# A reordered head of an attention and expert kernel: the first sequence's chain first on all engines

**Trace summary.** The page is one execution under the profiler, slowest core; times in us unless marked ns, Lnnn a source line. Parts: engine busy times, 40 slices in busy tenths (PEclk is TensorE's granted clock), DMA queues, the critical chain, the costliest instruction groups (busy, mean ns, idle before and its releaser), DMA issues.

```text
span 349.9 us, 7138 instructions
## 1 busy us (share of the span) xinstructions
PE 286.0 (82%) x2187; PEld 255.4 (73%) x2187; DVE 256.8 (73%) x992; ACT 189.3 (54%) x453; POOL 208.6 (60%) x229
## 2 busy tenths in 40 slices
PE   1967889798989899898569999999999999995000
PEld 1846658687878787774348999999999999995000
DVE  6859858968888869897795687777677677776331
ACT  3652355737474746543424777777777777773000
POOL 4000047537777777777777777577777777666300
PEclk9999989989999989999998999999999999999555
DMA  6689999904241412222243122233332383317999
GB/s 186 204 297 413 359 302 283 264 21 153 65 135 48 137 48 85 88 72 79 78 108 76 37 57 63 74 103 95 101 108 75 99 324 106 90 38 275 304 400 289
DMA packets 56165, 53.69 MB, mean 153 GB/s; under 512 B 6254, under 2 KB 50600, under 8 KB 55104
## 3 DMA queue, kind: packets, MB, share of 16 engines
q1 hardware_dynamic: 35648, 34.21, 30.0%
q0 software_dynamic: 8704, 11.07, 10.0%
q10 hardware_dynamic: 11776, 7.96, 8.3%
HBM read 23.31 MB, written 34.12 MB: 164 GB/s over the span
## 4 chain that ended last, share of the span: by engine, by line
PE 69%; DVE 16%; DMA 6%; issue 3%; ACT 3%; SPq 1%; POOL 0%; POOLq 0%; DVEq 0%; ACTq 0%
PE bank L779 33%; PE bank L617 4%; PE bank L635 4%; PE bank L572 3%; PE bank L598 3%; PE bank L579 3%; DVE top_idx L1181 3%; DMA shares<-yo,row_tokens 3%; PE bank L787 3%; PE bank L823 3%; DMA pair_late<-shares 2%; PE bank L681 2%; PE bank L669 2%; PE bank L625 2%; PE bank L556 2%
## 5 line engine op out<-in xcount | busy, mean ns | idle before, releaser
L509 POOL DMA_INDIRECT places<-xs,spot x128 | 125.7, 982 | 87.9 <-issue 84.8
L529 POOL DMA_INDIRECT shares<-yo,row_tokens x80 | 78.8, 985 | 30.0 <-issue 18.0
L1423 DVE SCALAR_TENSOR_TENSOR hid_lo<-bank,hid_hi 128x512 fp32r<-128x512 f32 x80 | 55.3, 692 | 22.4 <-ACT hid_hi L1004 21.3
L1004 ACT ACTIVATE hid_hi<-bank 128x512 fp32r<-128x512 f32 x80 | 47.8, 598 | 19.5 <-PE bank L779 14.7
L779 PE MATMUL bank<-rt_hi,w_hi 128*128 128x256 f32 x160 | 48.9, 306 | 0.0
L779 PE MATMUL bank<-hid_hi,w_hi 128*128 128x256 f32 x160 | 48.4, 303 | 0.0
L779 PE MATMUL bank<-rt_hi,w_lo 128*128 128x256 f32 x160 | 45.4, 284 | 0.0
L779 PE MATMUL bank<-rt_lo,w_hi 128*128 128x256 f32 x160 | 45.4, 284 | 0.0
L779 PE MATMUL bank<-hid_hi,w_lo 128*128 128x256 f32 x160 | 45.2, 283 | 0.0
L779 PE MATMUL bank<-hid_lo,w_hi 128*128 128x256 f32 x160 | 45.2, 283 | 0.0
L779 PEld LDWEIGHTS bank<-rt_hi,w_hi 128*128 128x128 f32 x160 | 30.7, 192 | 0.3 <-issue 0.3
(11 more groups left out here) (170 smaller groups left out, 628.2 us busy)
## 6 DMA issues: line engine op xcount, KB each, us to landing
places<-empty SPq DMA_DIRECT2D x8, 765.0 KB, 10.1
xs<-in_L_attn_x_dram SPq DMA_DIRECT2D x8, 512.0 KB, 5.0
shares<-zeros SPq DMA_DIRECT2D x8, 512.0 KB
shares<-xs SPq DMA_DIRECT2D x8, 512.0 KB
pair_early<-shares SPq DMA_DIRECT2D x4, 1024.0 KB, 5.1
out_dram<-xs ACTq DMA_DIRECT2D x8, 512.0 KB, 10.6
pair_late<-shares SPq DMA_DIRECT2D x4, 1024.0 KB, 7.4
rows<-places ACTq DMA_DIRECT2D x24, 153.0 KB, 2.2
```

The costliest lines, as they stand in the source:

```text
L509: g.indirect_dma_start(out=places, out_offset=bass.IndirectOffsetOnAxis(ap=spot[:, b.n, k, t:t + 1], axis=0), in_=xs[:, b.n, t, :], in_off ...
L529: g.indirect_dma_start(out=shares, out_offset=bass.IndirectOffsetOnAxis(ap=row_tokens[:, c % KEPT, k:k + 1], axis=0), in_=yo[:, c % KEPT, ...
L1004: f(hid_hl[0][:, v, 2 * h:2 * h + 2, :].rearrange("p i n -> p (i n)"), bank[2 + 2 * v + h][:], ACT.Relu).then_inc(h_hi_ready, 1)
L1423: v.scalar_tensor_tensor(out=lo, in0=bank[2 + 2 * w + h][:], scalar=0.0, in1=hi.bitcast(F32), op0=ALU.max, op1=ALU.subtract).then_inc(h_lo ...
```

**Timings so far.**

- median of 3 runs: 350.87 us (350.03 to 351.82)
- profiled execution, its own time: 351.57 us
- its span in the profile: 349.9 us
- TensorE (PE) busy: 286.0 us, 82%
- VectorE (DVE) busy: 256.8 us, 73%
- ScalarE (ACT) busy: 189.3 us, 54%
- GpSimd (POOL) busy: 208.6 us, 60%
- mean granted TensorE clock: 0.945 of full speed
- 30 to 40 us: PE, DVE, ACT busy: 8.49, 8.25, 3.91 us of 10
- 40 to 50 us: PE, DVE, ACT busy: 7.97, 5.73, 3.10 us of 10

**Computes.**

```python
def attn(x, w_qkv, w_out):            # x: (8, 1024, 128), already normalised
    q, k, v = split(x @ w_qkv.T)      # 16 heads of 8
    q, k = elu(q) + 1, elu(k) + 1
    kv = einsum('bhsd,bhse->bhde', k, v)
    out = einsum('bhsd,bhde->bhse', q, kv)
    out = out / maximum(einsum('bhsd,bhd->bhs', q, k.sum(axis=2)), 1e-6)[..., None]
    return out @ w_out.T
x = x + attn(layernorm(x), w_qkv, w_out)
h = layernorm(x)                      # 8192 tokens in one list
weights = softmax(h @ W_router.T + b_router)
top_vals, top_idx = top_k(weights, 2)
# each expert takes its first 1280 tokens in order: relu(h @ w1[e]) @ w2[e], times the weight
x = x + scatter_add(expert outputs)
```

**Modification.** The head of every engine is reordered. Sequence 0's instructions are issued first, and the second sequence's k and q come behind its routing, while VectorE chooses. So that they need not wait for each other's buffers, the two halves of k and q of sequence 1 lie in four banks, and the second half of o of sequence 0 in the banks of k and q. The first normalisation gives VectorE five tiles and ScalarE three (before four each). The copy of the weights comes behind it and is read from other banks. The statistics of sequences 3 to 5 leave the head, and those of 3 to 7 are made in steps 2 to 5. The loads of sequences 3 to 7 are issued behind the stores of the blank places. The 22 transposes that keep TensorE running ahead of the head become 12, the four clock matmuls ahead of `positions` go, and the six of step 2 write to another bank.

```diff
-HEAD_WARM = (14, 8)
+HEAD_WARM = (8, 4)
@@ banks
-            return b_o0 if c == 1 and isinstance(s.n, int) and s.n == 0 else b_k
+            return b_o0 if c == 1 and isinstance(s.n, int) and s.n <= 1 else b_k
+        def q_bank(s, c):
+            return b_o1 if c == 1 and isinstance(s.n, int) and s.n == 1 else b_q
+        def own_banks(s, c):
+            return c == 1 and isinstance(s.n, int) and s.n == 0
+        def o_banks(s, c):
+            return [b_k, b_q] if own_banks(s, c) else o_bank
@@ loads (SyncE)
             load_x(Seq.fixed(1))
-            with sp.Fori(1, NB // 2) as i:
-                for u in range(2):
-                    load_x(Seq(i * 2 + u, u, i))
+            load_x(Seq.fixed(2))
             sp.wait_ge(empty_set, 2)
             for e in range(E):
                 sp.dma_start(blank_v[e], empty[:].rearrange("p t c -> p (t c)")).then_inc(empty_stored, ON_QUEUE)
+            for n in range(3, NB):
+                load_x(Seq.fixed(n))
@@ TensorE
             pe.wait_ge(const_done, 8)
+            for k in range(HEAD_WARM[0]):
+                turn(b_o1[:, 0:P], ident[:], ident[:])
             pe.wait_ge(w_in, 3 * ON_QUEUE)
@@ head() of TensorE
                 turn_x(a, 0)
                 turn_x(a, 1)
+                pe.wait_ge(w_kept, 1)
                 make_k(a, 0)
                 make_k(a, 1)
+                mm(b_y[:, 0:E], ones_f[:], wr_raw_t[:], start=True, stop=True).then_inc(wr_summed, 1)
                 make_q(a, 0)
                 make_g(a, 0)
+                make_g(a, 1)
                 make_q(a, 1)
-                make_g(a, 1)
-                turn_x(b, 0)
-                keep_clock(6, b_o1)
                 turn_g(a)
-                turn_x(b, 1)
                 make_kv(a)
                 make_o(a, 0)
-                make_k(b, 0)
                 make_o(a, 1)
                 turn_o(a, 0)
                 make_y(a, 0)
-                make_k(b, 1)
                 turn_o(a, 1)
+                turn_x(b, 0)
                 make_y(a, 1)
                 turn_x1(a, 0)
-                make_q(b, 0)
                 turn_x1(a, 1)
                 route(a, 0)
                 route(a, 1)
+                make_k(b, 0)
+                turn_x(b, 1)
+                make_q(b, 0)
+                make_k(b, 1)
+                make_q(b, 1)
+                positions(a)
                 make_g(b, 0)
-                make_q(b, 1)
                 make_g(b, 1)
-                keep_clock(4, b_o1)
-                positions(a)
@@ head() of ScalarE
-                rough_root(a.shift(1 - AHEAD))
                 exp_k(a, 0)
                 exp_k(a, 1)
-                first_norm(b, 0)
+                rough_root(a.shift(1 - AHEAD))
                 exp_q(a, 0)
-                exp_q(a, 1)
-                keep_xt(b, 0)
-                first_norm(b, 1)
                 keep_g(a)
                 keep_gt(a)
+                exp_q(a, 1)
+                first_norm(b, 0)
+                first_norm(b, 1)
+                keep_ot(a, 0)
+                keep_ot(a, 1)
+                keep_xt(b, 0)
+                keep_x1t(a, 0)
+                keep_x1t(a, 1)
+                rough_root(a)
                 keep_xt(b, 1)
                 exp_k(b, 0)
...
@@ head() of VectorE
                 spread(a.shift(-AHEAD))
-                keep_weights()
                 newton(a.shift(-AHEAD))
                 half_norm()
+                keep_weights()
                 first_stats(1)
                 spread(a.shift(1 - AHEAD))
-                newton(a.shift(1 - AHEAD))
-                centre_router()
                 phi_k(a, 0)
                 phi_k(a, 1)
+                newton(a.shift(1 - AHEAD))
+                phi_q(a, 0)
+                centre_router()
                 first_stats(2)
-                phi_q(a, 0)
+                mask_kv(a)
                 phi_q(a, 1)
-                first_stats(3)
-                mask_kv(a)
-                first_stats(4)
                 normalise_o(a, 0)
-                first_stats(5)
-                phi_k(b, 0)
                 normalise_o(a, 1)
                 residual(a, 0)
-                phi_k(b, 1)
                 residual(a, 1)
                 spread(a)
-                phi_q(b, 0)
                 newton(a)
                 choose(a)
+                weigh(a)
+                phi_k(b, 0)
+                find_places(a)
+                phi_k(b, 1)
+                phi_q(b, 0)
                 phi_q(b, 1)
-                weigh(a)
-                find_places(a)
@@ step() of VectorE
                 do(normalise_o, 1, 0)
-                if t == 2:
-                    first_stats(6)
                 do(weigh, 2, first=1)
...
                 do(find_places, 2, first=1)
                 if t == 2:
-                    first_stats(7)
+                    first_stats(3)
+                    first_stats(4)
+                elif t <= 5:
+                    first_stats(t + 2)
```

More of the change, by code:

```diff
@@ L543, in _ @@
             pe.wait_ge(const_done, 8)
+            for k in range(HEAD_WARM[0]):
+                turn(b_o1[:, 0:P], ident[:], ident[:])
             pe.wait_ge(w_in, 3 * ON_QUEUE)
-            turn(b_t0[:, 3 * P:4 * P], w_raw[:, 3, :], ident[:])
+            turn(b_g[:, 3 * P:4 * P], w_raw[:, 3, :], ident[:])
             pe.wait_ge(lift_set, 1)
@@ L548, in _ @@
             for c in range(3):
-                turn(b_t0[:, c * P:(c + 1) * P], w_up[:, c, :], ident[:])
-            turn(b_t1[:, 0:E], wr_raw[:], ident[0:E, 0:E]).then_inc(w_turned, 1)
+                turn(b_g[:, c * P:(c + 1) * P], w_up[:, c, :], ident[:])
+            turn(b_o0[:, 0:E], wr_raw[:], ident[0:E, 0:E]).then_inc(w_turned, 1)
             def turn_x(s, c):
                 pe.wait_ge(xn_ready, s.n * CH + (c + 1))
+                if isinstance(s.n, int) and s.n == 0 and c == 0:
+                    pe.wait_ge(half_normed, 1)
+                if isinstance(s.n, int) and s.n == 1:
+                    if c == 0:
+                        pe.wait_ge(ot_ready[0], 1)
+                    else:
+                        pe.wait_ge(x1t_ready[1], 1)
                 wait(pe, x1t_ready[c], s.n - 1)
@@ L563, in make_k @@
                     wait(pe, phik_ready, s.n * CH + c)
+                if isinstance(s.n, int) and s.n == 1 and c == 0:
+                    pe.wait_ge(o_ready, CH)
                 for k in range(TC):
@@ L570, in make_q @@
                 pe.wait_ge(xt_ready[c], s.n + 1)
-                wait(pe, phiq_ready, s.n * CH + c)
-                mm(b_q[:], w_t[:, 0, :], xt[:, c, :], start=True, stop=True).then_inc(q_made, 1)
+                if q_bank(s, c) is b_q:
+                    wait(pe, phiq_ready, s.n * CH + c)
+                mm(q_bank(s, c)[:], w_t[:, 0, :], xt[:, c, :], start=True, stop=True).then_inc(q_made, 1)
             def make_g(s, c):
@@ L595, in make_o @@
                 pe.wait_ge(phiq_ready, s.n * CH + (c + 1))
-                wait(pe, o_ready, s.n * CH + c)
+                if isinstance(s.n, int) and s.n == 1 and c == 0:
+                    pe.wait_ge(phiq_ready, 2 * CH)
+                if not own_banks(s, c):
+                    wait(pe, o_ready, s.n * CH + c)
                 for k in range(TC):
-                    ins = mm(o_bank[k // 2][:, (k % 2) * 256:(k % 2) * 256 + ON],
+                    ins = mm(o_banks(s, c)[k // 2][:, (k % 2) * 256:(k % 2) * 256 + ON],
                              phiqt[:, s.u, c, k * P:(k + 1) * P], kvn[:], start=True, stop=True)
@@ L603, in turn_o @@
                 pe.wait_ge(o_ready, s.n * CH + (c + 1))
-                wait(pe, xt_ready[c], s.n + 2, NB)
+                if isinstance(s.n, int) and s.n == 0:
+                    pe.wait_ge(xt_ready[c], 1)
+                else:
+                    wait(pe, xt_ready[c], s.n + 2, NB)
                 wait(pe, x1t_ready[c], s.n)
@@ L613, in make_y @@
                     wait(pe, places_read, s.n)
+                    pe.wait_ge(wr_centred, 1)
                 else:
@@ L623, in turn_x1 @@
                 wait(pe, ot_ready[c], s.n + 1)
+                if isinstance(s.n, int) and s.n == 0 and c == 0:
+                    pe.wait_ge(xt_ready[0], 2)
                 for k in range(TC):
@@ L729, in step @@
                 if t in COLD:
-                    keep_clock(6, b_o1)
+                    keep_clock(6, b_t0)
                 do(make_o, 1, 0)
@@ L764, in step @@
                     centre_w1(6)
[L766 to L769, removed]
             for k in range(HEAD_WARM[1]):
@@ L837, in first_norm @@
                 elif isinstance(s.n, int) and s.n == 0:
-                    act.wait_ge(half_normed, 1)
+                    act.wait_ge(half_normed, 2)
                     act.sem_inc(xn_ready, 1)
                     return
-                for j in range(c * TC, (c + 1) * TC):
+                for j in range(c * TC, (c + 1) * TC - (1 if isinstance(s.n, int) and s.n == 0 else 0)):
```

(29 more changed lines are left out.)

**After the run.** Change in run time: -0.71%.

The changed kernel takes 348.87 us (median of 19 runs, 347.32 to 353.57) against 351.73 us of the kernel before in the same series (348.83 to 354.68): a ratio of 0.9929, 95% interval 0.9909 to 0.995. The profiled execution takes 349.92 us, with a span of 347.8 us. Each ratio in this document compares means over the runs in the fast state (in the experiments without the profiled run), so it is not the quotient of the medians beside it, which is 0.992 here.

A forecast was written before the change was run, and what follows sets the result against it. The head was taken as bound by dependences across engines, the later steps by TensorE. From 350.9 us, 7.5 us came off for an earlier step 2 and 0.3 us was added for statistics: near 343.6 us, range 340.5 to 347.5.

The forecast's parts named there:

- The predicted sum: Whole kernel: step 2 starts 7.5 us earlier, 0.3 us charged for later statistics, 350.9 us becoming near 343.6 us.
- statistics in the steps are nearly free: Steps 3 to 5: statistics 5, 6 and 7, 1.63 us each, fit VectorE's waits for y matmuls; 0.3 us charged in all.
- The account of what leaves the first chain: Head, VectorE: 4.9 us statistics, 2.0 phi_k and phi_q, 1.0 weight copy and followers; ScalarE and TensorE hold-ups 3 more.
- the three statistics that leave the head: Head, VectorE: three statistics of 1.63 us each leave the first sequence's chain, 4.9 us in all.
- the 11 us forecast: Head: the first sequence's choosing starts near 28.5 us instead of 39.30, 11 us earlier.
- The second sequence's work behind the choosing: Between choosing and step 2: phi_k, phi_q, make_g, copies, make_kv and six clock matmuls give back 3.5 us.
- GpSimd's sends: GpSimd: 128 sends, 47.1 to 217.5 us almost back to back, start with the first places and move forward too.
- The late clock stretches: Later steps, TensorE: five slow stretches from shorter warm-up and idling would take the 8 us away, giving 351 us.

**Where the prediction held and where it failed.**

The prediction was 343.6 us, 7.3 us below the time before (its terms add to 343.7 us); measured was a gain of 2.9 us (351.73 to 348.87 us).

**The main cause of the small gain is that TensorE ran the head at its slower rate, and that step 2 then waited for statistics.** The predicted sum put the second sequence's output matmuls, which start step 2, 7.5 us earlier. In the changed kernel they start at 45.55 us instead of 48.45: 2.9 us. With only a longer warm-up, 14 transposes ahead of the weights and 10 behind them instead of 8 and 4, they start at 40.84 us. In these two executions the 4.7 us between them are TensorE's rate, in two parts:

- 2.2 us ahead of the first choosing of experts. The change cut the warm-up from 22 transposes to 12 and left gaps in it; the 16 matmuls that make the first sequence's k took 3.50 us where they take 2.02 us behind the longer warm-up, and the choosing started at 32.43 us instead of 30.21. The prediction named the shorter warm-up as a risk, but looked for its price in the later steps, and put nothing for it into the sum. The Trainium skill, page "TensorE: Matmul & The Clock Gate", Part 1, says that "the default state is throttled, and activity releases the throttle"; the two traces agree, with the same matmuls at 3.50 and at 2.02 us.
- 2.5 us between the choosing and step 2, which took 13.1 us in the changed kernel (32.43 to 45.55) and 10.6 us with the longer warm-up (30.21 to 40.84). The granted clock was at 0.5, the 1.2 GHz level, from about 40 to 46 us in the first and at 1.00 in the second; the second of the two groups of g matmuls took 1.99 against 1.16 us, kv 0.79 against 0.49, the six clock matmuls 2.77 against 1.46. TensorE had stood waiting for the experts' mask before (1.00 us), but it did so with the longer warm-up too (1.02 us), and there the clock stayed. Both profiles of kernels with the longer warm-up have a clock of 1.00 from 28 to 58 us, and the five others, the kernel before among them, all fall to 0.5 somewhere between 31 and 50 us; two profiles are too few to say that the warm-up keeps the fall away.

The kernel before had such a fall in the same place: 0.5 from 45 to 48 us, kv 0.79 us and the six clock matmuls 2.65 us, where 0.49 and 1.46 are the fast times. That is an estimated 1.5 us in its 48.45 us. At the fast rate on both sides the new order therefore brings step 2 forward by about 6 us, not 7.5, and it is luck that the 7.6 us from 48.45 to 40.84 us come so near the forecast. Of the 4.6 us that the changed kernel lacks at step 2, 2.2 are the warm-up, about 1.0 the longer stretch at the slow clock, and about 1.4 the order itself, which was put too high. The change took ten clock matmuls out of the head in all, four ahead of the positions and six ahead of the first sequence's kv; what the six were worth no run shows.

**That statistics in the steps are nearly free was wrong.** The prediction read 1.6 us of waiting per step for the y matmuls and set a statistic of 1.63 us against each, and it charged nothing for step 2, which has two statistics before and after. But the change put both of them in one place (3.1 us, 52.7 to 55.8 us), ahead of the residual for which the next y matmuls wait; TensorE stood still 1.46 us for it. Before, one stood there and the other behind the first division. From step 2's first output matmuls to the second sequence's choosing it took 17.9 us where the kernel before took 16.0; with the statistics in gaps that VectorE really has it took 16.5 us. The single statistics of steps 3 to 5 cost 0.2, 0.2 and 0.4 us (steps of 17.79, 17.78 and 18.04 us against 17.61), 0.8 us in sum where 0.3 had been charged. The 1.6 us were a mean over waits of 1.28 us, three times, and of 1.99 and 2.28 us in the two steps with a slow stretch; a statistic of 1.63 us does not fit into 1.28.

**The account of what leaves the first chain was wrong in its parts.** It booked 4.9 us to the three statistics that leave the head. With the statistics alone moved, in the otherwise old kernel, the choosing started at 39.75 us, no earlier than at 39.30, and the kernel took 353.53 us against 352.95: there they had been standing in VectorE's waits. The whole new order brings the choosing 9.1 us forward (39.30 to 30.21 us at the fast rate), against the 11 us forecast; which of its parts earn them no run tells apart.

**What held.** The second sequence's work behind the choosing gives time back: from choosing to step 2 it went from 9.2 us to 13.1 us in the changed kernel. At the fast rate on both sides it went from about 7.7 us (9.2 less the estimated 1.5) to 10.6 us, 2.9 us, and 3.5 us had been put down for it. GpSimd's sends did move forward with the first places (from 47.1 to 39.5 us), and no send stands in the chain that ended last. The late clock stretches that the prediction feared did not multiply: one step of 19.1 us among the steps from the second choosing to the one before the last, where the kernel before had two. That is the larger part of why 1.0 us at the second choosing (64.48 to 63.45) grows to 1.6 us at the last (178.39 to 176.77) and 2.1 us at the end of the span, against the 0.8 us that the statistics take back.

With the longer warm-up and the statistics in the gaps together the kernel took 345.86 us against 352.12, ratio 0.9776 (0.9697 to 0.9854): with both costs taken away the gain is about the 2% that had been forecast for the change as it stood.

**What to carry to other kernels.**

Price the matmuls of a reordered head at both rates of TensorE, and leave its warm-up as it is in a change that moves the critical chain; shorten it in a change of its own. A wait of VectorE takes extra work for free only up to its own length, here 1.28 us at the fast clock and not the mean of 1.6, and what outlasts it delays whatever stands behind it in program order: look at each wait by itself and at what its end releases. An instruction on the listed chain is not always worth its own time, as something else may end just behind it (1.63 us on the chain, 0.1 us gained): take it out by itself before booking the gain.

**What the hardware showed that was not expected.**

- The granted clock of the profile reads 1.00 from 10 to 14 us in the changed kernel, and yet the matmuls of that stretch run at half rate (3.50 us for 16, where 2.02 is the fast time). At the start of an execution the duration of known matmuls is the better witness.
- The stretches at a granted clock of 0.5 come at other places in each profile, of the old kernel and of the new ones: at 45, 68, 123 and 185 us before, at 40, 135 and 183 us after, at 82, 137 and 171 us with the longer warm-up. One costs a step about 1.5 us (19.1 against 17.6 us), a long one in the last step 2.7 us (25.67 against 22.9 us). A gain of 2 us in one profile can be hidden by one of them, and single profiles should be compared step by step.
- Transposes alone bring the rate up here: in the kernel with the longer warm-up 14 transposes took 3.25 us (3.8 to 7.0 us) and the next ten 1.31 us. The Trainium skill, page "TensorE: Matmul & The Clock Gate", Part 4, has it that the full clock does not engage for transposes, as measured in another kernel; in this trace, where TensorE had done nothing but transposes up to then, they are followed by the fast rate, and the measurement decides.
